# Graph and expert layers in one kernel: block tables inside each path, pad blocks waiting for live blocks alone, transposed rows in two PSUM banks

### What is the reference?

```python
# N = 6250 nodes of 256, E = 200000 edges of 16 types
msg = h[edge_src] + relvectors[edge_rel]          # h = layernorm(x)
red = segment_sum(msg, edge_dst, num_segments=6250)
x = x + gru_cell(red, h, w_ih, w_hh, b_ih, b_hh)
# then 8 experts, each node goes to its best 2
xn = layernorm(x)
_, idx = top_k(xn @ Wg + bg, 2)
mask = one_hot(idx, 8).sum(axis=-2)
h = gelu(einsum('td,edh->teh', xn, W1) + b1)      # exact gelu, hidden size 512
y = einsum('teh,ehd->ted', h, W2) + b2
x = x + einsum('ted,te->td', y, mask)
```

### What does the change do?

`tables` is called at the end of each path instead of behind both, so VectorE runs it ahead of its jump. SyncE reads the places of the first two blocks ahead of its waits for the scatters. `first_blocks` loses the term `dead`, which made a block of pads wait for every block before it; it now waits for the live ones, as many as the tables count. Odd blocks are transposed into PSUM bank 1 and even ones into bank 5, and the transpose of block b waits for the low rows of block b-2 to be taken, not b-1.

```diff
@@ sync
+            def block_row(b):
+                return sp.value_load(tab[0:1, b:b + 1], min_val=0, max_val=NE * RS)
+
             sp.wait_ge(tab_ready, 1)
+            rows_at = [block_row(b) for b in range(2)]
             for n in range(2):
                 sp.wait_ge(scattered[n], 64 * ((TILES + 1 - n) // 2))
...
-                at = sp.value_load(tab[0:1, b:b + 1], min_val=0, max_val=NE * RS)
+                at = rows_at[b] if b < 2 else block_row(b)
@@ scalar, high_rows
-                nc.scalar.activation(xh[:, b % 2, :, :].rearrange("p k t -> p (k t)"), P[5][:, :], ACT.Copy).then_inc(xh_ready, 1)
+                nc.scalar.activation(xh[:, b % 2, :, :].rearrange("p k t -> p (k t)"), P[5 - 4 * (b % 2)][:, :], ACT.Copy).then_inc(xh_ready, 1)
@@ vector
             def fast():
...
+                tables()
 
             def general():
                 count[0] = before_paths
+                late[0] = 0
...
+                tables()
 
             paths(dve, fast, general)
...
             def first_blocks():
...
-                of, earlier, dead = brow[:, 0, :], brow[:, 6, :], brow[:, 7, :]
+                earlier = brow[:, 6, :]
                 after(nc.vector.tensor_tensor(len_[:, :, :], le[:, :, :], n_b.unsqueeze(1).to_broadcast(shape), ALU.mult))
-                nc.vector.tensor_scalar(dead, of, float(NE) - 0.5, None, ALU.is_ge)
                 after(nc.vector.tensor_reduce(earlier, len_[:, :, :], AX, ALU.add))
-                after(nc.vector.tensor_tensor(dead, dead, blocks, ALU.mult))
-                after(nc.vector.tensor_tensor(earlier, earlier, dead, ALU.max))
...
             def low_rows(b):
                 dve.wait_ge(xh_ready, b + 1)
-                nc.vector.tensor_tensor(xl[:, b % 2, :, :].rearrange("p k t -> p (k t)"), P[5][:, :],
+                nc.vector.tensor_tensor(xl[:, b % 2, :, :].rearrange("p k t -> p (k t)"), P[5 - 4 * (b % 2)][:, :],
...
-            tables()
             take_w1(0)
@@ tensor, turn
                 pe.wait_ge(x_in[b % XR], 16 * (b // XR + 1))
-                if b:
-                    pe.wait_ge(xl_ready, b)
+                if b >= 2:
+                    pe.wait_ge(xl_ready, b - 1)
                 else:
                     pe.wait_ge(slots_ready, TILES)
...
-                        ins = nc.tensor.transpose(P[5][:, at:at + 128], xrows[:, b % XR, j, k * 128:(k + 1) * 128], ident[:, :])
+                        ins = nc.tensor.transpose(P[5 - 4 * (b % 2)][:, at:at + 128], xrows[:, b % XR, j, k * 128:(k + 1) * 128], ident[:, :])
```

More of the change, by code:

```diff
@@ L425, in gnn_ffn_kernel @@
             len_ = late("len", [1, BLOCKS, NE])
-            brow = late("brow", [1, 8, BLOCKS])
+            brow = late("brow", [1, 7, BLOCKS])
             firsts = late("firsts", [1, 2 * BLOCKS], I32)
@@ L1398, in low_weights, with after, tables @@
                                                ALU.mult, ALU.subtract).then_inc(w_low, 1)
+            late = [0]
+            def after(ins):
+                late[0] += 1
+                ins.then_inc(late_chain, 1)
+                dve.wait_ge(late_chain, late[0])
+            def tables():
+                first, lower, blocks = rowc[0:1, 0:NE], rowc[0:1, NE:NE + NE * NE], rowc[0:1, NE + NE * NE:NROWC]
+                lower = lower.rearrange("p (a b) -> p a b", a=NE)
+                dve.wait_ge(slots_ready, TILES)
+                n_e, n_b, cum = nb[:, 0:NE], nb[:, NE:2 * NE], nb[:, 2 * NE:3 * NE]
+                wide = len_[:, 0:NE, :]
+                after(nc.vector.tensor_tensor(n_e, carry[0:1, :], first, ALU.subtract))
+                after(nc.vector.tensor_scalar_add(nb_i[:, 0:NE], n_e, float(TB - 1)))
+                after(nc.vector.tensor_scalar(nb_i[:, NE:2 * NE], nb_i[:, 0:NE], 8, None, ALU.logical_shift_right))
+                after(nc.vector.tensor_copy(n_b, nb_i[:, NE:2 * NE]))
+                after(nc.vector.tensor_tensor(wide, lower, n_b.unsqueeze(1).to_broadcast([1, NE, NE]), ALU.mult))
+                after(nc.vector.tensor_reduce(cum, wide, AX, ALU.add))
+                shape = [1, BLOCKS, NE]
+                after(nc.vector.tensor_tensor(le[:, :, :], cum.unsqueeze(1).to_broadcast(shape), blocks.unsqueeze(2).to_broadcast(shape), ALU.is_le))
+                of, before, past, rest, row, which = [brow[:, n, :] for n in range(6)]
+                step = nb[:, 3 * NE:4 * NE]
+                nc.vector.memset(step, 0.0)
+                nc.vector.tensor_reduce(of, le[:, :, :], AX, ALU.add)
+                after(nc.vector.tensor_scalar(which, blocks, -float(TB), None, ALU.mult))
+                after(nc.vector.tensor_tensor(step[:, 0:NE - 1], carry[0:1, 1:NE], carry[0:1, 0:NE - 1], ALU.subtract))
+                after(nc.vector.scalar_tensor_tensor(step, n_b, float(TB), step, ALU.mult, ALU.add))
+                after(nc.vector.tensor_tensor(len_[:, :, :], le[:, :, :], step.unsqueeze(1).to_broadcast(shape), ALU.mult))
+                after(nc.vector.tensor_scalar(row, which, carry[0:1, 0:1], float(-TB), ALU.add, ALU.add))
+                nc.vector.tensor_scalar(past, of, float(NE) - 0.5, float(NE * RS), ALU.is_ge, ALU.mult)
+                after(nc.vector.tensor_reduce(before, len_[:, :, :], AX, ALU.add))
+                after(nc.vector.tensor_scalar(tab[:, BLOCKS:2 * BLOCKS], of, float(NE - 1), None, ALU.min))
+                after(nc.vector.tensor_tensor(row, row, before, ALU.add))
+                nc.vector.tensor_tensor(tab[:, 0:BLOCKS], row, past, ALU.max).then_inc(tab_ready, 1)
+                dve.wait_ge(tab_ready, 1)
@@ L1579, in first_blocks @@
                 shape = [1, BLOCKS, NE]
-                blocks = rowc[0:1, NE + NE * NE:NROWC]
-                of, earlier, dead = brow[:, 0, :], brow[:, 6, :], brow[:, 7, :]
+                earlier = brow[:, 6, :]
                 after(nc.vector.tensor_tensor(len_[:, :, :], le[:, :, :], n_b.unsqueeze(1).to_broadcast(shape), ALU.mult))
-                nc.vector.tensor_scalar(dead, of, float(NE) - 0.5, None, ALU.is_ge)
                 after(nc.vector.tensor_reduce(earlier, len_[:, :, :], AX, ALU.add))
-                after(nc.vector.tensor_tensor(dead, dead, blocks, ALU.mult))
-                after(nc.vector.tensor_tensor(earlier, earlier, dead, ALU.max))
                 nc.vector.tensor_scalar_add(brow_i[:, 0:BLOCKS], earlier, 1.0)
```

### What did one profiled run look like?

One profiled execution on the slowest core, in us unless ns is written; L12 is line 12 of the kernel. 1 busy time (PEld: TensorE's weight loads), 2 busy tenths in 40 slices (PEclk: granted clock), 3 DMA queues, 4 the chain that ended last, 5 costly groups with the idle time before them and its releaser, 6 DMA issues. The chain is left out here.

```text
span 1508.6 us, 35899 instructions
## 1 busy us (share of the span) xinstructions
PE 1272.0 (84%) x12781; PEld 1043.0 (69%) x12781; DVE 982.7 (65%) x2766; ACT 713.0 (47%) x1465; POOL 984.3 (65%) x868
## 2 busy tenths in 40 slices
PE   1258898999999989999999988787871999999995
PEld 1235576767777767666777777676771899999994
DVE  7856655766777666787788877776564555555552
ACT  6524344554555434444444433333231676776773
POOL 2077775777777777777777777777742355555554
PEclk9559999999999999999999999898975899999998
DMA  9586634544555444554554444444437455555551
GB/s 291 174 210 199 187 105 113 137 138 140 142 145 143 126 127 132 140 143 143 143 143 141 144 132 116 119 117 117 112 80 275 101 90 93 93 88 93 93 89 25
DMA packets 131973, 201.49 MB, mean 134 GB/s; under 512 B 28358, under 2 KB 99551, under 8 KB 130643
## 3 DMA queue, kind: packets, MB, share of 16 engines
q0 software_dynamic: 60032, 110.76, 31.0%
q1 hardware_dynamic: 71763, 88.35, 20.1%
HBM read 152.08 MB, written 51.10 MB: 135 GB/s over the span
## 5 line engine op out<-in xcount | busy, mean ns | idle before, releaser
L742 POOL DMA_INDIRECT ring<-h_table,idx x648 | 673.8, 1040 | 270.6 <-issue 211.8
L1753 PE MATMUL P<-hs,amat 128*126 128x512 f16 (+2 forms) x1470 | 380.6, 391 | 0.0
L860 ACT ACTIVATE amat<-P 128x300 f16<-128x300 f32 (+2 forms) x436 | 183.0, 470 | 246.7 <-PE P L1740 244.4
L796 POOL DMA_INDIRECT out_dram<-yo,xrows x112 | 177.4, 1584 | 165.4 <-DVE yo L1617 111.0
L1753 PEld LDWEIGHTS P<-hs,amat 128*126 128x126 f16 (+2 forms) x1470 | 173.0, 132 | 81.2 <-issue 6.3
L1735 PE MATMUL P<-cone,lone 128*128 128x294 f16 (+5 forms) x920 | 179.2, 297 | 41.4 <-ACT amat L860 30.1
L1608 DVE SCALAR_TENSOR_TENSOR gl<-gT,scales,gh 128x512 f16<-128x512 f32 x112 | 84.7, 757 | 140.0 <-ACT gh L987 140.0
L751 POOL DMA_INDIRECT expert_rows<-xrow,slots x100 | 123.7, 1237 | 64.0 <-DVE slots L1360 35.0
L1217 DVE TENSOR_TENSOR cone<-src_t,twice 128x1176 f16<-128x1176 f16 (+5 forms) x230 | 165.1, 718 | 0.0
L1967 PE MATMUL P<-xh,w_all 128*128 128x256 f16 x896 | 158.1, 275 | 0.0
L1980 PE MATMUL P<-w_all,gh 128*128 x896 | 149.8, 273 | 0.7 <-DVE gl L1608 0.7
(11 more groups left out here) (244 smaller groups left out, 2663.9 us busy)
## 6 DMA issues: line engine op xcount, KB each, us to landing
raw<-in_L_ffn_W_dram SPq DMA_DIRECT2D x32, 512.0 KB
xrows<-expert_rows SPq DMA_DIRECT2D x56, 257.0 KB, 3.3
ring<-h_table,idx POOLq DMA_INDIRECT x648
w_parts<-parts SPq DMA_DIRECT2D x16, 512.0 KB, 7.7
w_all<-w_parts SPq DMA_DIRECT2D x8, 1024.0 KB, 15.5
h_in<-h_table SPq DMA_DIRECT2D x25, 250.0 KB
x<-in_x_dram SPq DMA_DIRECT2D x25, 250.0 KB
out_dram<-x SPq DMA_DIRECT2D x25, 250.0 KB
```

The source lines that it names most:

```text
L742: nc.gpsimd.indirect_dma_start(out=ring[:, r, j, :], out_offset=None, in_=h_dram, in_offset=bass.IndirectOffsetOnAxis(ap=idx[:, slot, g * ...
L796: nc.gpsimd.indirect_dma_start(out=out, out_offset=bass.IndirectOffsetOnAxis(ap=xrows[:, b % XR, j, D:D + 1].bitcast(I32), axis=0), in_=yo ...
L860: nc.scalar.activation(amat[:, b % 2, :, s * aw:(s + 1) * aw], bank[:, 0:HIS * aw].rearrange("p (h w) -> p h w", w=aw), ACT.Copy).then_inc ...
L1753: nc.tensor.matmul(both, amat[:, b % 2, hi, 0:used], hs[:, hi, :], start=(hi == 0), stop=False)
```

### How fast was the old version?

| what | value |
|---|---|
| time, median of 3 runs | 1512.19 us (1511.35 to 1514.44) |
| profiled execution | 1510.94 us, span 1508.6 us |
| TensorE (PE) busy | 1272.0 us, 84% of the span |
| VectorE (DVE), ScalarE (ACT), GpSimd (POOL) busy | 982.7, 713.0, 984.3 us |
| TensorE busy from 1300 to 1400 us | 100.00 us, granted clock 1.00 |
| granted clock of TensorE from 1158 to 1176 us | 0.50 |
| DMA traffic, 1163 to 1164, 1164 to 1165, 1165 to 1166 us | 37, 6, 0 GB/s |

### What was expected?

The prediction took the expert stage as bound by TensorE from about 1177 us, so only its two ends could move: 1512.2 - 1.5 (start) - 3.2 (end) = 1507.5 us, range 1504.5 to 1511.0 us.

### Did it help?

The edit hardly moved the run time (-0.39%).

| | before | after |
|---|---|---|
| time, median of 20 runs | 1512.79 us (1509.05 to 1515.11) | 1508.03 us (1500.57 to 1514.52) |
| ratio | | 0.9961, 95% interval 0.9949 to 0.9974 |
| profiled execution, span | 1510.94, 1508.6 us | 1508.00, 1505.7 us |
| TensorE, VectorE, GpSimd busy | 1272.0, 982.7, 984.3 us | 1265.2, 982.8, 992.4 us |

Faster by 0.39% by the ratio, an interval of 3.9 to 7.7 us. Single executions lie up to 14 us apart, so a term of 1 or 2 us isn't read from whole times. It is read inside a trace, from a fixed point: the end of VectorE's last cast of `slots` (t0), the last thing that both kernels do ahead of everything that the change touches. t0 is at 1152.71 us before and 1154.63 us after (in the eight traces of this document from 1149.15 to 1159.15 us), so most of the spread of whole times arises ahead of it.

What follows compares the result with a forecast made beforehand.

Steps and rivals of the forecast that it cites:

- its two terms: Gains at the two ends of the expert stage: 1.5 us at the start, 3.2 us at the end.
- The end: Expert stage's end: last two blocks, both pads, wait for live blocks alone, so the last adds go 3.2 us sooner.
- the next to last block goes at about 1491.1 us: GpSimd's adds at the end: waiting for live blocks alone, next to last at 1491.1 us, last at 1494.8 us.
- The count that the forecast gives: End of the expert stage: 12500 slots in 256s, by which the last two blocks are pads.
- The first load: SyncE's first row load, stage start: earlier tables gain about 1 us behind the scatters' landing, including a 0.58 us read.
- The second bank: TensorE's second transpose, stage start: its 1.50 us wait for the only bank goes, leaving about 0.9 us gained; nothing later.
- The clock: TensorE at stage start, half speed: if the clock rises at the same moment, half of both start gains is lost.
- The forecast's 1.5 us: Start of the expert stage: total gain taken for the first load and second bank, allowing for the clock.
- The strongest way to the other side: VectorE's wait behind the jump grows by over 5 us; 10 us more ends at about 1513 to 1516 us.

### Why was the prediction right, and where its steps were off?

The forecast was 1507.5 us from 1512.2, a gain of 4.7 us. Measured were 1508.03 us from 1512.79 by the medians, 4.8 us, or 5.9 us by the ratio of 0.9961 (3.9 to 7.7 us). Inside the two traces the stretch from VectorE's last cast of the graph layer to the end shrank from 355.89 to 351.07 us, by 4.8 us. The total fits, but its two terms were each off, and in opposite ways; that they cancel is luck.

**The cause of the measured gain.** Between the two traces it lies at the two ends of the expert stage: 2.8 us up to the last output (340.93 to 338.12 us) and 2.0 us behind it (6.28 to 4.31 us), the remaining hundredths being the tail. Three causes are shown, each by an experiment: blocks of pads that no longer wait for one another, 2.0 us at the end; SyncE's read of a block's place moved ahead of its last wait, 0.8 us; the second bank, 0.9 us. The first is the largest, and together they make 3.7 us. The other 1.1 us of the start in this pair of traces are not shown to be the change's: 0.85 us because the DMA traffic ended sooner (11.55 and 10.70 us behind the cast), 0.3 us from when TensorE's clock rose. Both of these moved as much between traces of one and the same start.

- *The end: right in kind, 1.2 us too large.* The forecast said that both last blocks are pads and that neither would wait for a landing any more, 3.2 us. It was 1.97 us. Putting the old term back alone brought the last add from 4.31 to 6.48 us behind the last output, and the kernel before with only this term removed had 4.51 us: the effect is shown in both directions. What failed is the step "the next to last block goes at about 1491.1 us". Blocks 0 to 53 are live, and block 54, the first pad, waits for all live ones, so also for block 53, whose adds went out just ahead. Its idle time is 2.95 us before and 2.92 us after. With pads that wait for nothing its adds began 0.77 us behind its output instead of 2.04 us, and the last add at 3.05 us: the missing 1.26 us. The count that the forecast gives, 12500 slots in blocks of 256, leaves anything from 49 to 56 live blocks, since each expert rounds up for itself. That exactly the last two are pads came true, but it doesn't follow from that count.
- *The first load: the mechanism right, the size 0.8 us.* The forecast counted on 1 us, not on the 5.1 us by which the tables came sooner, since the landings ahead of the load would take over. It took 0.58 us for a read of a table value from VectorE's rows; on SyncE it is 1.05 us from the last wait's end to the load, of which the early read saves 0.8 us. SyncE's read of a place and the issue used to follow the last wait: the wait ended at 1164.8 us and the load left at 1165.86 us. In the kernel before the load left 1.60 us behind the end of the DMA traffic, and with the read alone put back behind the waits it left 1.62 us behind it; in the changed kernel it left 0.83 us behind it, and 0.77 to 0.88 us in three more traces with the tables and the reads ahead. The load came 1.62 us sooner in all, and the other 0.85 us are the traffic's. What the tables' 5.1 us are worth depends on the landings. With the traffic over at 10.7 us they did nothing but make room for the read. With the tables behind the paths and the traffic over at 10.0 us the load left 2.6 us behind its end instead of 0.8, so there late tables cost 1.8 us.
- *The second bank: right.* Forecast 0.9 us, measured 0.93 us: with one bank again, 3.52 us from the first transpose to the first matmul of layer one, with two 2.59 us. As forecast nothing came of it later: TensorE is busy for 100.00 of 100 us with one bank or two.
- *The clock: right against one trace, wrong against the other.* The forecast took back 0.4 us for the case that TensorE's clock rises at the same moment as before. Between the kernel before and the changed one it did not: it rose 24.5 us behind the last cast before and 21.0 us after, that is 4.8 and 3.8 us behind the first matmul of layer one. Nothing was taken back; 0.3 us were added (first matmul to last output 321.25 us before, 320.94 us after). But the kernel before with only the pads changed, whose start is the old one, had its rise at 20.6 us, 2.0 us behind that matmul, and the same stretch took 320.19 us. Against it the changed kernel began layer one 1.36 us sooner (18.54 and 17.18 us) and had its last output only 0.61 us sooner (338.73 and 338.12 us): 0.75 us were taken back, about half, as the forecast allowed for. In seven of the eight traces the rise lies 20.6 to 21.2 us behind the cast, although the first matmul of layer one lies anywhere from 16.7 to 18.5 us; the kernel before is the one that differs. At half clock each microsecond of waiting for the rise costs half a microsecond (TensorE runs 13 rows of matmuls in 2.40 us at the granted clock of 0.51 and 25 at 1.00), 1.4 us for the 2.75 us between the two old starts, of which 1.06 are found. The Trainium skill, "TensorE: Matmul & The Clock Gate", Part 1, has the throttled clock as the default and a moment of rise that varies by 500 ns either way, by where the first matmul falls in the hardware's own count. The traces agree that the moment varies, but by more: 2.0 to 4.8 us behind the first matmul of layer one for the same code order.
- *How large the start is.* The kernel before with only the pads changed stands 0.84 us behind the changed kernel from cast to end (351.91 against 351.07 us), while the kernel before stands 2.84 us behind the changed kernel with the old pads' term (355.89 against 353.05 us). Both differences measure the same parts of the change, its start. So the start is worth 0.8 to 2.8 us, with 1.1 us of that range from when the first load left (12.06 and 13.15 us with the same code, as the DMA traffic ended at 10.40 and 11.55 us) and 1.1 us from the clock. The forecast's 1.5 us lies within it.

The strongest way to the other side, VectorE's wait behind the jump growing by over 5 us, did not come: it is 4.63 us after the change, and it ended 5.9 us ahead of VectorE's first low rows.

**What stays open.** The traces put the change at 2.8 to 4.8 us (2.0 at the end, 0.8 to 2.8 at the start), and the 20 runs at 3.9 to 7.7 us. They overlap, but the three steps shown one by one make only 3.7 us, part of which the clock can take back, and a part from the graph layer isn't excluded: the last cast of the graph layer ends anywhere from 1149.15 to 1159.15 us in the eight traces, and the diff changes nothing ahead of it but the code's length. It wasn't tried. Why the traffic ends and the clock rises when they do isn't shown either, nor whether the change has a hand in it. Timing the pads' term alone gave 0.9988 (0.9965 to 1.0012), too wide to settle it.

### What carries over to other kernels?

When a wait is gated by the last of several things, making one of them 5 us sooner buys only what stood behind the last: here the tables' 5.1 us made room for a read ahead of the landing, worth 0.8 us. Padding blocks need a check of which real block they stand next to, since the first of them inherits the wait for the last real one. A gain of 2 us in a kernel whose whole times spread by 14 us is read from a fixed point inside the trace, and needs more than one trace of each side: with the same code the marks of this stage moved by 1 to 2 us. Where two traces differ, measure from the event that releases the stretch (here the end of the DMA traffic): the load's distance from it was 1.60 and 1.62 us with the read behind the waits and 0.77 to 0.88 us with it ahead, in every trace where the landings came last.

### What did the runs show of the hardware?

- A wait at VectorE's first instruction behind the jump out of the path stood in every trace: idle for 5.61 us with no releaser before, 4.63 to 5.88 us in the others. With the tables ahead of it, it moved behind them and stayed of that size. What it consists of isn't shown.
- Reading a table value on SyncE costs more than the load itself: TENSOR_LOAD took 0.49 us for the first and 0.27 us as the median, but in the kernel before, from the last wait's end to the DMA's issue it is 1.05 us. The Trainium skill, "DMA: Bandwidth & Descriptors", section "Latency and other measured facts", states a floor of about 600 ns for such a load; these rows lie below it for the load alone and above it for the whole read. SyncE's own rows before the change:

```profile
L718 SPq TENSOR_LOAD <-tab x6: 268/272/488, 1164.8 to 1171.4; - x6
L718 SPq FUSED_REGOPS  x6: 152/152/192, 1165.4 to 1171.7; - x6
L719 SPq DMA_DIRECT2D xrows<-expert_rows x6: 378/378/416, 1165.9 to 1172.2; - x6
```

They give the shortest, median and longest in ns, and the first and last start: 1.1 us pass from the first start of the read to the first issue.
